# An attention and mixture-of-experts block: three of four batches routed during attention, and 8 instead of 65 fills of the routed rows

## The chip, the cores and the metric

The kernel runs on one core of a Trainium2 chip. The time is that of the device in microseconds (us), from a run of the whole program; each of its engines (PE or TensorE, DVE or VectorE, ACT or ScalarE, POOL or GpSimd, SP or SyncE) works through a queue of its own, and waits on semaphores for the others. Transfers are started from SP's queue and, for rows at addresses that are data, from POOL's.

## The reference

x has 4 batches of 1024 rows of 128 values. Its modulation (scale, shift and gate of each batch, from a small vector c) is left out here.

```
h = layernorm(x) * (1 + ca) + sa
x = x + ga * attention(h)                      # 16 heads of 8 values, softmax over 1024 keys
h = layernorm(x) * (1 + cb) + sb
gates = (h @ gate_w + gate_b) / temperature    # 8 experts
weights, indices = top_k(gates, 2); weights = softmax(weights)
e(h) = gelu(h @ W1[e] + b1[e]) @ W2[e] + b2[e] # 128 -> 512 -> 128
x = x + gb * sum over the two chosen e of weight * e(h)
```

## The kernel before

P = 128 partitions. Rows stand in 8 groups g of 512 (two to a batch, KG = 2), each in 4 tiles of 128 (GT = 4).

**Attention** takes 64 heads, n = 8i + s, in the order of batches, 16 to each. For a head TensorE makes each score twice. scores_for_max (L1263), two heads ahead, puts query rows against 1024 keys in two PSUM banks, and DVE's reduce_max (L955) takes the row maximum: 8 such tiles a head (qt or kt = 0 to 7), two pairs of banks in turn. split_max on POOL (L527) cuts the maxima into three bf16 parts, transpose_shift on PE (L1291), at step j = 6 of 16 of the next head, turns them, ScalarE copies them, and SP stores them into the query stack as three more rows of the contraction. Then scores (L1280) gives shifted scores in one bank of three in turn, ScalarE's exp (L764) makes probabilities from them, two to each kt, and pv (L1308) sums them with v and a column of ones. Every second head, at kt = 5, transpose_out (L1297) turns the sums of two heads and DVE (row_sums, normalise) divides by the row sums into o_all.

**Output work inside attention.** In iterations i = 2 to 7 of 8 heads, group i - 2 is finished: POOL stages it (stage_out L625), PE turns it at s = 3 (features_first L1331), ScalarE copies, PE projects it at s = 5 (project_out L1339), DVE adds the residual (L976) and at s = 7 the four row statistics (L882). Groups 6 and 7 are done behind attention.

**Routing** stands behind attention, for all 8 groups one after the other. DVE makes the modulated rows (h2_rows L1014), PE turns them (h2_columns L1396) and gives gate logits (router L1407); DVE chooses the two best experts of each of 512 rows and counts (choose L1045); PE ranks the rows within an expert by triangular and all-ones matmuls (ranks L1416); DVE makes destinations (positions L1082); POOL sends each row, with weight and number, to its two places in rows_dram (L658): 8 transfers of 128 rows of 520 B a group. row_buf is a ring of four groups, so h2_rows and positions wait for sends of four groups before. Each expert has N = 4096 places in rows_dram. All places are filled with empty rows in advance: 65 transfers from no_rows by SP (clear_rows L374), one a head inside attention.

**Expert units.** The totals give a list of 23 units of 512 rows of one expert (L1111 to L1124). SP loads rows and weights of each unit (L433 to L455), PE runs up and down, DVE and ScalarE split values in a high and a low part, POOL sends the weighted rows back (L662), and the last stage adds.

The order on every engine is the order in which the code is written. SP's, behind attention, is this, with row_of and expert_of reading unit_at:

```
for step in range(-4, UNITS):
    for load, u in ((load_x, step + 4), (load_w1, step + 3), (load_w2, step + 2)):
        if 0 <= u < UNITS:
            load(u)
```

Of the kernel before, what the change touches and what calls it, by code (L numbers as in the profile page):

```python
# [26 lines left out]
def adaln_block(nc, x_d, wq_d, bq_d, wk_d, bk_d, wv_d, bv_d, wo_d, bo_d,  # L27
# [22 lines left out]
    LATE = (NG - KG) * GT  # L50
# [19 lines left out]
    SHIFT_AT, OUT_AT, AO_AT = 6, 5, 11  # L70
    AO_SLOTS = (3, 7)
    OUT_SLOTS = (0, 1, 2, 4, 5, 6)
# [5 lines left out]
    with ctx:  # L78
# [39 lines left out]
        iota_e = sb("iota_e", [P, E])  # L118
# [11 lines left out]
        e_first = sb("e_first", [P, GT, E])  # L130
# [5 lines left out]
        lg = sb("lg", [P, GT, E])  # L136
        eight_v = sb("eight_v", [P, GT, 8])
        eight_i = sb("eight_i", [P, GT, 8], U32)
        top_f = sb("top_f", [P, 2, GT])
        hot = sb("hot", [P, 2, GT, E])  # L140
        chosen = sb("chosen", [P, KG, GT, E], BF16)
        tally = sb("tally", [P, 2, E], BF16)
        tally_g = sb("tally_g", [P, E])
        gap = sb("gap", [P, KG, 3, GT])
        rank = sb("rank", [P, GT, E])
        rank_k = sb("rank_k", [P, 2, GT, E])
        pos_f = sb("pos_f", [P, 2, GT])
        pos = sb("pos", [P, KG, 2, GT], U32)
# [5 lines left out]
        unit_at = sb("unit_at", [P, 2], I32)  # L154

# [59 lines left out]
        def st_place(s, j):  # L215
            return (2 * SLOTS + 1) * s + j + (j >= SHIFT_AT) + (s > AO_SLOTS[0]) + (s in AO_SLOTS and j >= AO_AT)

        def st_bank(s, j):
            return bank(st_place(s, j) % SBANKS)

        def shift_bank(s):
            return bank((st_place(s, SHIFT_AT) - 1) % SBANKS)[0:NPART * QT, 0:P // 2].bitcast(BF16)

        def ao_bank(s):
            return bank((st_place(s, AO_AT) - 1) % SBANKS)

        def mx_place(s, qt):
            return QT * s + sum(x < s for x in OUT_SLOTS) + qt + (s in OUT_SLOTS and qt >= OUT_AT)

        def mx_bank(s, qt):  # L230
            return MBANK + 2 * (mx_place(s, qt) % 2)

        def out_bank(s):
            return MBANK + 2 * ((mx_place(s, OUT_AT) - 1) % 2)
# [3 lines left out]
        rows_dram = nc.dram_tensor("rows_dram", (E * N + BLK, ROW), F32, kind="Internal").ap()  # L238
# [21 lines left out]
        st_ready, exp_done, mx_ready, mx_free, k_chain, k_second, nmax_split, nmaxT_ready, nmaxT_evac = (  # L260
            sem(n) for n in ("st_ready", "exp_done", "mx_ready", "mx_free", "k_chain", "k_second", "nmax_split", "nmaxT_ready", "nmaxT_evac"))
        pv_done, pv_evac, oT_ready, rsum_ready, o_done, v_staged = (
            sem(n) for n in ("pv_done", "pv_evac", "oT_ready", "rsum_ready", "o_done", "v_staged"))
        o_staged, xg_ready, ao_ready, ao_evac, y_mm, x2_ready = (
            sem(n) for n in ("o_staged", "xg_ready", "ao_ready", "ao_evac", "y_mm", "x2_ready"))
        modB_mm, modB_copied, modB_ready, rows_made, x2T_ready, h2_ready, g_mm = (
            sem(n) for n in ("modB_mm", "modB_copied", "modB_ready", "rows_made", "x2T_ready", "h2_ready", "g_mm"))
        h2_copied, logit_gap, gap_exp, wts_ready, chosen_ready, tally_done, rank_mm, pos_ready = (
# [30 lines left out]
        def _(sp):  # L299
# [64 lines left out]
            def store_shift(m_count, s):  # L364
                sp.wait_ge(nmaxT_evac, 1 + m_count)
                sp.dma_start(q_stack[rows_of(s, ROWS, KROWS), place(s), :], nmaxT[:, s, :]).then_inc(shift_loaded[s], 16)

            for s in range(AHEAD - 1):
                store_shift(s + 1, s)
# [1160 lines left out]
```

## Time and profile before

| | us |
|---|---|
| median of 3 runs (lowest, highest) | 1052.32 (1052.18, 1052.8) |
| the profiled execution's own time | 1047.57 |
| its span, first to last instruction | 1045.8 |
| busy in the span: PE, DVE, ACT, POOL | 870.6, 854.5, 726.6, 335.7 |

The profile is of one execution. Busy times are of the whole span; PEld is the weight load of TensorE, which overlaps its matmuls. In a timeline a row is one instruction or several alike that follow each other: start, time from the first's start to the last's end, engine, line of the kernel, operation, out<-in, shape, count, and in brackets how long the engine had been idle before it and for what. SPq is SP's queue issuing a transfer.

### The profile page before, as it was taken

What the parts mean: (1) busy time and instruction counts of PE and PEld (TensorE: products, weight loads), DVE (VectorE), ACT (ScalarE), POOL (GpSimd) and SP (SyncE); (2) the same over time, 40 slices, a digit from 0 to 9 for tenths busy, and PEclk for the clock granted to TensorE, in tenths of its full rate; (3) what the DMA queues carried; (4) which work ended last, traced back from release to release, by engine and by line L of the source; (5) the groups of instructions that cost most, each with busy time, mean ns of one, the idle gap of its engine ahead of it and who ended that gap; (6) DMA issues with size and microseconds to landing.
All of it is one profiled execution on the core that took longest, in us unless ns stands there. A gap on an engine that the chain in (4) does not pass through costs nothing.

```text
span 1045.8 us, 21222 instructions
## 1 busy us (share of the span) xinstructions
PE 870.6 (83%) x7543; PEld 367.1 (35%) x7543; DVE 854.5 (82%) x1320; ACT 726.6 (69%) x1393; POOL 335.7 (32%) x673
## 2 busy tenths in 40 slices
PE   4669999999999999999999999999533129999970
PEld 3421222222232232232222222222332117888850
DVE  6999999999999999999999999995465315777755
ACT  2735889888888888888898888888311026777740
POOL 4451331021112103113112103104167722666670
PEclk9976999999999999999999999999855558999995
DMA  3341032113113112212212212101011136777726
GB/s 112 128 145 56 22 115 101 38 51 110 48 43 113 52 38 92 67 49 83 74 52 78 68 51 91 64 33 63 1 39 52 51 114 191 237 243 236 240 89 241
DMA packets 56373, 98.51 MB, mean 94 GB/s; under 512 B 12500, under 2 KB 23567, under 8 KB 56272
## 3 DMA queue, kind: packets, MB, share of 16 engines
q1 hardware_dynamic: 51280, 88.71, 25.9%
q0 software_dynamic: 4992, 8.48, 2.3%
q8 instruction: 60, 0.98, 0.4%
q14 instruction: 41, 0.34, 0.1%
HBM read 54.19 MB, written 44.39 MB: 94 GB/s over the span
## 4 chain that ended last, share of the span: by engine, by line
PE 51%; ACT 22%; DVE 10%; issue 7%; POOL 5%; DMA 3%; DVEq 1%; SPq 0%; POOLq 0%; ACTq 0%
ACT probs L764 21%; PE psum L1318 16%; PE psum L1287 15%; PE psum L1467 6%; PE psum L1479 5%; POOL rows_dram L658 4%; DVE nmax L957 4%; PE psum L1275 3%; PE psum L1304 2%; DMA rows_dram<-row_buf,pos 1%; PE psum L1456 1%; POOL y_dram L667 1%; ACT pv_sb L740 1%; PE psum L1489 1%; PE psum L1344 1%
## 5 line engine op out<-in xcount | busy, mean ns | idle before, releaser
L957 DVE TENSOR_REDUCE nmax<-psum 128x1 f32<-128x1024 f32 x512 | 593.4, 1217 | 35.3 <-PE psum L1275 32.1
L764 ACT ACTIVATE probs<-psum 128x512 f32<-128x512 f32 x1024 | 554.3, 594 | 82.9 <-PE psum L1287 77.5
L1275 PE MATMUL psum<-k_stack,q_stack 48*128 48x512 bf16 x1024 | 330.1, 391 | 13.1 <-DVE nmax L957 10.3
L1287 PE MATMUL psum<-q_stack,k_stack 51*128 51x512 bf16 x1024 | 327.2, 385 | 14.4 <-ACT probs L764 6.5
L1318 PE MATMUL psum<-probs,v_stage 128*32 128x256 f32 x4096 | 328.3, 392 | 1.1
L532 POOL CAST nmax_p<-nmax 128x8 bf16<-128x8 f32 x64 | 12.2, 191 | 504.7 <-DVE nmax L957 504.7
L1318 PEld LDWEIGHTS psum<-probs,v_stage 128*32 128x32 f32 x4096 | 81.5, 108 | 200.1 <-ACT probs L764 144.5
L1287 PEld LDWEIGHTS psum<-q_stack,k_stack 51*128 51x128 bf16 x1024 | 70.2, 93 | 226.9 <-ACT probs L764 147.4
L667 POOL DMA_INDIRECT y_dram<-y_rows,unit_to x92 | 98.7, 1072 | 77.7 <-DVE y_rows L1154 55.6
L1136 DVE TENSOR_TENSOR hid_hl<-hid,hid_hl 128x512 fp32r<-128x512 f32 x92 | 63.7, 692 | 42.1 <-ACT hid_hl L810 40.5
L1275 PEld LDWEIGHTS psum<-k_stack,q_stack 48*128 48x128 bf16 x1024 | 66.4, 94 | 35.4 <-DVE nmax L957 25.6
L1467 PE MATMUL psum<-xuT,w1u 128*128 128x512 f32 x276 | 72.4, 413 | 5.3 <-DMA w1u<-w_dram 2.7
L1479 PE MATMUL psum<-hid_hl,w2u 128*128 128x512 f32 x276 | 70.3, 404 | 0.0
L658 POOL DMA_INDIRECT rows_dram<-row_buf,pos x64 | 62.2, 972 | 25.2 <-issue 15.5
L808 ACT ACTIVATE hid<-psum,w1u 128x512 f32<-128x512 f32 x92 | 60.9, 690 | 6.3 <-PE psum L1467 5.9
L1467 PEld LDWEIGHTS psum<-xuT,w1u 128*128 128x128 f32 x276 | 54.5, 199 | 19.3 <-DMA w1u<-w_dram 3.4
L1479 PEld LDWEIGHTS psum<-hid_hl,w2u 128*128 128x128 f32 x276 | 50.4, 189 | 10.5
L1403 PE MATMUL psum<-ident,row_buf 128*128 128x128 f32 x32 | 8.9, 433 | 45.4 <-DVE row_buf L1028 45.4
L818 ACT ACTIVATE yT<-psum,w2u 128x512 f32<-128x512 f32 x23 | 15.9, 689 | 36.2 <-PE psum L1479 36.2
L1456 PE MATMUL psum<-ident,xu 128*128 128x128 f32 x92 | 14.7, 285 | 30.6 <-DMA xu<-rows_dram 30.6
L799 ACT ACTIVATE xuT<-psum 128x512 fp32r<-128x512 f32 x23 | 13.8, 598 | 37.7 <-PE psum L1456 35.5
L1142 DVE TENSOR_TENSOR xuT<-psum,xuT 128x512 fp32r<-128x512 f32 x23 | 15.9, 691 | 25.8 <-ACT xuT L799 25.5
(176 smaller groups left out, 737.1 us busy)
## 6 DMA issues: line engine op xcount, KB each, us to landing
rows_dram<-no_rows SPq DMA_DIRECT2D x65, 260.0 KB, 2.1
w1u<-w_dram SPq DMA_DIRECT2D x23, 514.0 KB, 4.6
w2u<-w_dram SPq DMA_DIRECT2D x23, 512.5 KB, 5.1
xu<-rows_dram SPq DMA_DIRECT2D x23, 260.0 KB, 2.7
w_dram<-w_parts SPq DMA_DIRECT2D x8, 514.0 KB, 3.9
w_dram<-w_parts SPq DMA_DIRECT2D x8, 512.5 KB, 5.4
w_raw<-in_L_ffn_W SPq DMA_DIRECT2D x16, 256.0 KB, 3.1
y_in<-y_dram SPq DMA_DIRECT2D x8, 512.0 KB, 6.8
```

The lines of the kernel that those rows point to most:

```text
L658: nc.gpsimd.indirect_dma_start(rows_dram, bass.IndirectOffsetOnAxis(ap=pos[:, k, n, t:t + 1], axis=0), row_buf[:, r, n, t, :], None).then_ ...
L667: nc.gpsimd.indirect_dma_start(y_dram, bass.IndirectOffsetOnAxis(ap=unit_to[:, u, t:t + 1], axis=0), y_rows[:, q, t, :], None, bounds_chec ...
L764: nc.scalar.activation(probs[:, kt % RING, half * 512:(half + 1) * 512], st_bank(s, j), ACT.Exp, scale=SCALE).then_inc(exp_done, 1)
L808: ins = nc.scalar.activation(hid[:, fc, :], bank(fc), ACT.Gelu, bias=bias)
L957: nc.vector.tensor_reduce(nmax[:, s, qt:qt + 1], bank(mx_bank((s - AHEAD) % SLOTS, qt), 2), AX.X, ALU.max, negate=True).then_inc(mx_free, 1)
L1136: nc.vector.tensor_tensor(low, hid[:, fc, :], high.bitcast(F32), ALU.subtract).then_inc(low_done, 1)
L1275: ins = mm(bank(at + half), q_stack[rows_of(s, 0, ROWS), place(s), qt * P:(qt + 1) * P], k_stack[rows_of(s, 0, ROWS), place(s), half * 512 ...
L1287: mm(st_bank(s, j), k_stack[rows_of(s, 0, KROWS), place(s), kt * P:(kt + 1) * P], q_stack[rows_of(s, 0, KROWS), place(s), half * 512:(half ...
L1318: last = mm(bank(PV)[32 * j:32 * j + 32, 0:PVW], v_stage[:, s, kt, :], probs[:, kt % RING, j * PVW:(j + 1) * PVW], start=kt == 0 and s % 2 ...
L1456: ins = nc.tensor.transpose(bank(6)[:, t * P:(t + 1) * P], xu[:, q, t, 0:D], ident[:, :])
L1467: ins = mm(bank(fc), w1u[:, q, a * F + fc * P:a * F + (fc + 1) * P], xuT[:, q, b, :], start=j == 0, stop=j == 2)
L1479: ins = mm(bank(4), w2u[:, q, a * F + fc * P:a * F + (fc + 1) * P], hid_hl[:, q, b, fc, :], start=fc + j == 0, stop=fc == FC - 1 and j == 2)
```

## The change

- The placement of extra work in attention is in two tables (score_extra, max_extra), keyed by head and step, from which banks and all semaphore counts are numbered in order. Loops run over n = 0 to 63.
- While the 16 heads of batch r + 1 run (h = 0 to 15), batch r (r = 0, 1, 2) is finished, both of its groups together: staged at h = 0, turned at h = 1 and 2, projected at 2 and 3, with residual and statistics there; moments at h = 4 on DVE; POOL makes the inverse deviations and the modulated rows (before, DVE and ScalarE) behind the splits of h = 4 and 5; PE turns them at 6 and 7; logits at 8; DVE chooses at 9 and 10, 8 tiles at a time, one small step behind each reduce; ranks by two matmuls of 64 columns at 11, positions at the end of 11; POOL sends 4 x 4 transfers a batch behind the splits of h = 11 to 14. Logits and ranks go from PSUM to SBUF through ScalarE.
- Batch 3 goes the same way behind attention, with its rows made by DVE.
- Each expert has REGION = N + 512 places. SP fills one block for the places that hold no unit (E * REGION), inside attention, and behind the totals 8 blocks of 512 rows, each from the end of an expert's rows (ends_at). The loads of the first weights go ahead of the waits for fills and sends.
- POOL's split of the weights moves from s = 5 to s = 1 (but for i = 0), its add of the bias from s = 6 to s = 2, one staging of v from s = 4 to s = 6.

```
-    SHIFT_AT, OUT_AT, AO_AT = 6, 5, 11
-    AO_SLOTS = (3, 7)
-    OUT_SLOTS = (0, 1, 2, 4, 5, 6)
+    SHIFT_AT, OUT_AT = 6, 5
+    REGION = N + BLK
...
+        for r in range(EARLY):
+            h = H * (r + 1)
+            score_extra[h + 1, 11], score_extra[h + 2, 11] = ("turn", KG * r), ("turn", KG * r + 1)
+            max_extra[h + 2, 2], max_extra[h + 3, 2] = ("project", KG * r), ("project", KG * r + 1)
+            score_extra[h + 6, 11], score_extra[h + 7, 11] = ("columns", KG * r), ("columns", KG * r + 1)
+            score_extra[h + 8, 11], score_extra[h + 11, 2] = ("logits", r), ("ranks", r)
...
-                    if not first:
-                        clear_rows(SLOTS * (i - 1) + s)
...
+                if n == 4:
+                    sp.wait_ge(no_rows_made, 1)
+                    clear_rows(E * REGION)
...
-            for r in range(ROW_RING):
-                sp.wait_ge(rows_sent[r], NG // ROW_RING * 2 * GT * 16)
             sp.wait_ge(w_stored, 32 * (E + 1))
+            sp.wait_ge(ends_ready, 1)
+            for e in range(E):
+                clear_rows(sp.value_load(ends_at[0:1, e:e + 1], min_val=0, max_val=E * REGION))
             sp.wait_ge(units_ready, 1)
...
+            load_w1(0)
+            load_w2(0)
+            load_w1(1)
+            sp.wait_ge(rows_cleared, (E + 1) * 16)
+            for r in range(ROW_RING):
+                sp.wait_ge(rows_sent[r], NG // ROW_RING * 2 * GT * 16)
             for step in range(-4, UNITS):
...
+            for n in range(HEADS):
+                i, s, r, h = n // SLOTS, n % SLOTS, n // H - 1, n % H
+                if s == 0:
+                    stage_v(i, 1, RING + QT * SLOTS * i)
+                if n + AHEAD < HEADS:
+                    split_max(n + AHEAD, (n + AHEAD) % SLOTS)
+                if s == (1 if i else 5):
+                    split_weights(i)
+                if s == 2:
+                    add_bias(i)
...
+                if r >= 0:
+                    if h == 0:
+                        for g in (KG * r, KG * r + 1):
+                            stage_out(g)
+                    if h == 4:
+                        rstd_of(2 + r, slice(PT * r, PT * r + PT))
+                        pool.wait_ge(rstd_ready, 3 + r)
+                    if h in (4, 5):
+                        rows_made_here(KG * r + h - 4)
+                    if 11 <= h <= 14:
+                        send_rows(KG * r + (h - 11) // 2, (h - 11) % 2)
...
+                mm(at, before[:, :], chosen[:, :, :].rearrange("p e t -> p (e t)"), start=True, stop=False)
+                mm(at, ones_b[:, :], counts[:, r % 2, :, :].rearrange("p e t -> p (e t)"),
+                   start=False, stop=True).then_inc(score_ready, 1)
```

**Where instructions move.** DVE before, heads 20 to 23, around the first group finished there (L957 the reduce, L964 and L970 the output rows of two heads):

```order
L970 TENSOR_TENSOR o_all<-psum,rsum 128x128
L957 TENSOR_REDUCE nmax<-psum 128x1 x8
L981 TENSOR_TENSOR x_sb<-psum,x_sb 128x512
L957 TENSOR_REDUCE nmax<-psum 128x1 x8
L964 RECIPROCAL rsum<-psum 128x16
L970 TENSOR_TENSOR o_all<-psum,rsum 128x128
L957 TENSOR_REDUCE nmax<-psum 128x1 x8
L884 BN_STATS stats<-x_sb 128x6
```

DVE now, from the head h = 8 of the first routed batch on (L1032 is the reduce):

```order
L1041 TENSOR_TENSOR o_all<-psum,rsum 128x128
L1032 TENSOR_REDUCE nmax<-psum 128x1 x4
L1085 TENSOR_TENSOR lg<-lg_raw,gbiasB 128x64
L1032 TENSOR_REDUCE nmax<-psum 128x1
L1092 TENSOR_SCALAR lg<-lg,rtemp 128x64
L1032 TENSOR_REDUCE nmax<-psum 128x1
L1097 MAX eight_v<-lg 128x8 x4
L1032 TENSOR_REDUCE nmax<-psum 128x1
L1097 MAX eight_v<-lg 128x8 x4
L1032 TENSOR_REDUCE nmax<-psum 128x1
L1102 TENSOR_TENSOR gap<-eight_v 128x8
```

The choosing, behind attention before, stands between reduces, one piece behind each. POOL now, at h = 11 to 12 of a batch (L565 to L573 are split_max):

```order
L565 CAST nmax_p<-nmax 128x8
L567 TENSOR_TENSOR nmax_r<-nmax,nmax_p 128x8
L569 CAST nmax_p<-nmax_r 128x8
L571 TENSOR_TENSOR nmax_r<-nmax_r,nmax_p 128x8
L573 CAST nmax_p<-nmax_r 128x8
L690 DMA rows_dram<-row_buf,pos 37376x130 x4
L565 CAST nmax_p<-nmax 128x8
```

Before, these sends stood in blocks of eight behind attention:

```order
L500 TENSOR_SCALAR vareps<-var 128x8
L502 TENSOR_TENSOR rstd<-vareps,mhalf 128x8
L652 COPY row_buf<-dest 128x8
L658 DMA rows_dram<-row_buf,pos 33280x130 x8
L652 COPY row_buf<-dest 128x8
```

The next head's split now waits behind four sends.

## Rows read from the trace of the kernel before

**Rows 1.** Windows: length, busy PE, PEld, DVE, ACT, POOL; clock, DMA share, GB/s
```profile
86.00:740.00 654.00, 632.86 (x6372) 184.56 (x6368) 598.55 (x596) 568.18 (x1125) 132.40 (x452) 0.99 0.20 66
740.00:849.00 109.00, 29.51 (x233) 27.45 (x233) 55.33 (x305) 11.56 (x26) 67.12 (x76) 0.55 0.12 40
```

**Rows 2.** Timeline of POOL: the first and the last send of rows (start us, us)
```profile
763.71 1.24 POOL L658 DMA_INDIRECT rows_dram<-row_buf,pos  x1 [6.19 <-DVE pos L1101]
...
845.53 0.96 POOL L658 DMA_INDIRECT rows_dram<-row_buf,pos  x1 [0.30 <-issue]
```

**Rows 3.** Timeline of all engines: the start of the expert units
```profile
849.08 1.50 SPq L438 DMA_DIRECT2D xu<-rows_dram  x2
...
853.71 0.69 DVE L1142 TENSOR_TENSOR xuT<-psum,xuT 128x512 fp32r<-128x512 f32 x1 [23.45 <-ACT xuT L799]
...
855.35 0.34 SPq L438 DMA_DIRECT2D xu<-rows_dram  x1
...
855.72 2.50 PE L1467 MATMUL psum<-xuT,w1u 128*128 128x512 f32 x5 [2.68 <-DMA w1u<-w_dram]
856.45 0.34 SPq L443 DMA_DIRECT2D w1u<-w_dram  x1
```

**Rows 4.** Timeline of all engines: from the last attention output to the first positions
```profile
741.21 1.83 DVE L1023 SCALAR_TENSOR_TENSOR h_t<-x_sb,mean,scB 128x128 f32<-128x128 f32 x4
741.36 1.28 POOL L636 COPY qf<-o_all 128x512 f32<-128x512 f32 x2 [8.40 <-DVE o_all L970]
...
744.25 1.14 DVE L1023 SCALAR_TENSOR_TENSOR h_t<-x_sb,mean,scB 128x128 f32<-128x128 f32 x4
...
747.53 1.92 PE L1335 MATMUL psum<-ident,qf 128*128 128x128 f32 x8
...
749.37 2.41 PE L1344 MATMUL psum<-wo_ga,kf 128*128 128x128 f32 x16
...
751.62 0.96 PE L1412 MATMUL psum<-gate_w,hT 128*128 128x8 f32 x8
...
755.37 0.19 DVE L1049 TENSOR_TENSOR lg<-psum,gbiasB 128x32 f32<-128x32 f32 x1
...
755.67 1.70 POOL L502 TENSOR_TENSOR rstd<-vareps,mhalf 128x8 f32<-128x8 f32 x1
...
757.97 0.17 DVE L1077 CAST tally<-tally_g 128x8 bf16<-128x8 f32 x1
...
761.63 1.85 PE L1412 MATMUL psum<-gate_w,hT 128*128 128x8 f32 x8
```

**Rows 5.** Timeline of DVE: eight-reduce runs in a quiet stretch of attention
```profile
196.60 9.33 DVE L957 TENSOR_REDUCE nmax<-psum 128x1 f32<-128x1024 f32 x8 [0.18 <-PE psum L1275]
...
236.96 9.42 DVE L957 TENSOR_REDUCE nmax<-psum 128x1 f32<-128x1024 f32 x8 [0.18 <-PE psum L1275]
```

**Rows 6.** Timeline of DVE: the same where one group is projected in eight heads
```profile
400.15 9.33 DVE L957 TENSOR_REDUCE nmax<-psum 128x1 f32<-128x1024 f32 x8 [0.18 <-PE psum L1275]
...
410.78 0.28 DVE L884 BATCH_NORM_STATS2 stats<-x_sb 128x6 f32<-128x128 f32 x1
...
412.10 0.28 DVE L884 BATCH_NORM_STATS2 stats<-x_sb 128x6 f32<-128x128 f32 x1
...
481.75 3.49 DVE L957 TENSOR_REDUCE nmax<-psum 128x1 f32<-128x1024 f32 x3 [0.18 <-PE psum L1275]
```

**Rows 7.** Timeline of POOL: the shift's split, its first and last of five operations
```profile
433.80 0.19 POOL L532 CAST nmax_p<-nmax 128x8 bf16<-128x8 f32 x1 [8.76 <-DVE nmax L957]
...
434.88 0.19 POOL L540 CAST nmax_p<-nmax_r 128x8 bf16<-128x8 f32 x1
```

**Rows 8.** Timeline of PE: the transpose that waits for this split
```profile
436.23 0.22 PE L1293 MATMUL psum<-ident_b,nmax_p 128*24 128x128 bf16 x1
```

**Rows 9.** POOL's line 614, the weights' split: ns min/median/max, first and last start
```profile
L614 POOL TENSOR_TENSOR w_parts<-w_raw,w_parts x16: 1270/1272/1278, 151.2 to 723.3; 128x512 fp32r<-128x512 f32 x16
```

**Rows 10.** Section 5 of the page: the sends inside the expert units
```profile
L667 POOL DMA_INDIRECT y_dram<-y_rows,unit_to x92 | 98.7, 1072 | 77.7 <-DVE y_rows L1154 55.6
```

More of the change, by code:

```diff
@@ L213, in place @@
             return s // 4 * 2 + s % 2
[L215 to L228, printed above, removed]
@@ L846, in link, with mark, settled @@
                 dve.wait_ge(dve_chain, chain[0])
-            for e in range(E):
-                last = nc.vector.memset(iota_e[:, e:e + 1], float(e))
+            def mark(ins):
+                chain[0] += 1
+                ins.then_inc(dve_chain, 1)
+            def settled():
+                dve.wait_ge(dve_chain, chain[0])
             def silu():
@@ L1011, in _ @@
-            for i in range(ITERS):
-                attention(i, first=i == 0, last=i == ITERS - 1, outs=i >= KG)
-            def h2_rows(g):
+                    reduce_max(m, qt)
+            for n in range(HEADS):
+                for kt in range(QT):
+                    if (n, kt) in max_extra:
+                        kind, which = max_extra[n, kt]
+                        if kind == "out":
+                            out_rows(which)
+                        else:
+                            residual(which)
+                    if n + AHEAD < HEADS:
+                        reduce_max(n + AHEAD, kt)
+                    if n >= H:
+                        route(n // H - 1, n % H, kt)
@@ L1103, in _ @@
-            for g in range(NG):
-                choose(g)
-                if g + KG < NG:
-                    if g + KG == NG - KG:
-                        dve.wait_ge(rstd_ready, 4)
-                    h2_rows(g + KG)
-                positions(g)
-            dve.wait_ge(totals_mm, 1)
+                last.then_inc(last_rows_made, 1)
+            r = B - 1
+            for g in (NG - 2, NG - 1):
+                residual(g)
+                stats_of(g, range(GT))
+            halves_joined(r)
@@ L1323, in _ @@
+            SCORE_EXTRA = {"shift": transpose_shift, "turn": turn_out, "columns": turn_rows, "logits": router, "ranks": ranks}
+            MAX_EXTRA = {"out": transpose_out, "project": project_out}
             pe.wait_ge(stacks_cleared, 2)
@@ L1326, in _ @@
                     if m and qt == QT // 2:
[L1327 removed]
+                        transpose_shift(m - 1)
                     for half in range(2):
[L1329 to L1337 removed]
@@ new lines, in _ @@
+            for kt in range(QT - 2, QT):
+                pv(HEADS - 1, kt)
+            transpose_out(HEADS // 2 - 1)
+            pe.wait_ge(dest_made, 1)
+            for g in (NG - 2, NG - 1):
+                turn_out(g)
+            for g in (NG - 2, NG - 1):
+                project_out(g)
+            for g in (NG - 2, NG - 1):
+                turn_rows(g)
+            router(B - 1)
+            ranks(B - 1)
+            pe.wait_ge(score_read, score_at["totals",] + 1)
+            mm(score_bank("totals")[:, 0:E], ones_b[:, :], counts[:, (B - 1) % 2, :, PT - 1], start=True, stop=True)\
+              .then_inc(score_ready, 1)
```

947 lines of the change are left out of this document (508 added, 439 removed).

## The prediction

> **What bounds the kernel now.** I read the page's 40 slices first (where is the clock low, who is busy), then the windows by stage, the chain of waits, and the timeline at the seams. The windows show two kernels in one [rows 1]: from 86 to 740 us attention, with TensorE, VectorE and ScalarE busy for 633, 599 and 568 of 654 us at a granted clock of 0.99; from 740 to 849 a stretch where POOL alone is busy for more than half (67 of 109 us) and the clock is 0.55 (the 1.2 GHz level, after engines that waited). The last attention output is staged at 741.36 [rows 4], the first send of rows starts at 763.71, the last at 845.53 [rows 2], and SP's first load of routed rows at 849.08 [rows 3]. So the stretch is 22.35 + 81.82 + 3.55 = 107.7 us, and 63 steps between 64 sends take 1.30 us each: POOL's queue paces it, since DVE waits for sends and not the reverse. All of this is on the path, as the expert units need every row.
>
> In attention the pace is finer. A quiet four heads go from 196.60 to 236.96, 10.09 us a head [rows 5]. Eight reduces in a row take 9.33, so one each 1.16 us and 9.3 a head; with the output rows of each second head VectorE has some 0.5 us of spare a head. With one group's output work in eight heads (one projection, half of 2.41 us for two on PE [rows 4], a residual, four statistics) these take 81.60 [rows 6], against 8 x 10.09 = 80.7: **0.9 us a group**. The statistics show how spare absorbs: 0.28 each, but a reduce plus one takes 1.32 against 1.16, 0.16 more.
>
> **The tail, term by term.** 48 of 64 sends leave it. What is left for the last batch, from 741.36 on:
> - Staging 0.64 for the first group (half of 1.28), a hand-off of 0.1, and transposes to projection 1.84 (747.53 to 749.37): 2.6. PE no longer turns other rows ahead of these.
> - Projection's start to the end of the inverse deviations, 749.37 to 757.37: 8.0, as now. At 10.6.
> - The rows of two groups on DVE: four runs of 1.14 and gaps, 4.6; then transposes and copy of the second, 1.84 as above. At 17.0.
> - Router for both groups: 2 x 1.85 = 3.7 at the low clock [rows 4], 1.9 at the high one. I take 3.7, since the clock was low by 761, and 0.3 for the new copy through ScalarE. At 21.0.
> - Choosing: 755.37 to 758.14, 2.8, for four tiles. Eight tiles in one pass: only the top-8 and index operations double, so between 2.8 and 5.6; I take 4.1. Ranks by two matmuls, copy and four small operations: 2.1. Hand-off to POOL 0.6 (0.1 to 1.2). At 27.8.
> - Sixteen sends: 15 x 1.30 less two address copies, 19.3. Eight fills and three weight loads now run beside them; SP issues one each 1.10 us (855.35 to 856.45) [rows 3], so eleven are out 12 us after the totals, before the sends end: hidden, and without this cover they would add their 12 us. For queues they share I add 0.8 (0 to 3).
> - Last send to first load: 3.55.
>
> Sum 51.5, against 107.7: **56.2 saved**. With weights there early, unit 0 starts when its low parts are made (853.71 + 0.69 = 854.40) and not at 855.72 [rows 3]: **1.3** more. The table load of ScalarE and what follows stay. By the ends of these terms, 52 to 61 saved.
>
> **What attention pays**, three times (batches 0 to 2, each during the next one's 16 heads; h counts those):
> - Router, 16 matmuls between two halves of a tile at h = 8: 2 x 0.96 = 1.9 at the high clock [rows 4]. The projection of 1.2 with all that goes with it cost 0.9, so part is hidden: 1.5 (1.2 to 1.9).
> - Choosing, weights, positions on DVE at h = 9 to 11: 4.1 + 1.8 = 5.9 if all adds, 3.9 if each of 20 places gives back 0.1 as the statistics do. Spare of three heads 1.5, and PE's two banks let DVE be some 0.5 late. So 1.9 to 4.4; I take 3.3.
> - Seven moment operations at h = 4, 0.17 to 0.2 each: 1.3 less spare: 0.5 (0 to 1.3).
> - Two more sets of transposes with copies (h = 6, 7): 0.3 (0 to 1.2). Both groups' output work in neighbouring heads instead of apart: 0.4 (0 to 1.2).
> - DVE beside POOL. Four row operations that take 1.14 alone (744.25) took 1.83 beside a POOL copy (741.21) [rows 4], 0.69 more. At h = 10 the weights' split on POOL falls on DVE's one-hot, choosing and scan: 1.0 (0 to 2).
>
> The Trainium skill ("SBUF — State Buffer", section "SBUF: two separate sides") states it harder: the two engines share a port pair under an exclusive lock, and whichever comes second blocks for the other's whole instruction. By that rule four DVE operations could each stand behind a 128x512 POOL operation, 4 x 1.27 = 5.1 a batch [rows 9] and not 1.0, which makes 12 us more and 1028; the 0.69 agrees in kind.
>
> Sum 7.0 a batch, **21.0 in all** (13 to 33). The fills of 65 blocks that leave SP in attention cost nothing now, as no wait there names them; POOL makes the rows in slack (below).
>
> **Total:** -56.2 - 1.3 + 21.0 = -36.5. The profiled execution took 1047.6 (span 1045.8), 4.7 under the median of 1052.3; so 1011.1 profiled, and a median of **1016 us**.
>
> **Rivals.**
> - *Nothing is absorbed.* DVE and PE have no real spare where the operations land: 5.9 + 1.3 + 1.9 + 1.2 + 1.2 = 11.5 a batch, 34.5 in all, 1029. For it: reduces stand back to back in runs of eight. Against it: statistics cost 0.16 for 0.28.
> - *Nearly all is absorbed.* 3 us a batch, the router and some of h = 9: 9 in all, 1004. For it: ScalarE and PE wait at each shift. Against it: the 0.9 of one group.
> - *POOL late, and the whole slower.* The split of the shift takes 1.27 (433.80 to 435.07) [rows 7] and PE wants it at 436.23 [rows 8], 1.16 later. So POOL may do 10.1 - 1.27 + 1.16 = 10.0 us of other work a head. Inverse deviations and rows at h = 4 need about 8 (2.0, a 128x512 pass with two operands 1.27 [rows 9], a copy 0.64, and four passes of 128x128), four sends 5.1. If a send beside a busy DVE took over 2.5 us, PE would wait in 12 heads; at 3.3 us the 36.5 are spent and the change is slower, at 3.6 by 14 us: 1066. Against it: the sends of the expert units, beside a busy DVE, have a mean of 1.07 [rows 10].
> - *The fills come last.* Should a fill land only after the sends, the unit's first load waits; each us of that is on the path, some 8 us, 1024.
>
> The Trainium skill has a rule for the third, in the same section's note on "the DVE blocks DMA trap": while VectorE runs an operation that takes both ports, GpSimd can't write its descriptors. By it, sends stretch; the 1.07 against 0.96 is all that these rows show of it.
>
> **How the numbers follow.** Forecast 0.73; nothing absorbed 0.12; nearly all absorbed 0.08; fills last 0.03; POOL late and slower 0.04 (of this, 0.01 no change). The forecast's own ends, tail 52 to 61 and attention 13 to 33, are not reached together; with the second and third case the range is 1003 to 1030, which leaves out under 2 in 10. A measurement of this kernel tells about 0.2% (2 us) from no change. Faster 0.96, same 0.01, slower 0.03.
>
> **What would show it.** Twelve bursts of four POOL sends inside attention at about 1.3 us each, then sixteen at the end; about 28 us from the last staging to the first of those, 19 to 20 for them, one SP row of the unit's load 3.5 behind the last. A batch of 16 heads with routing should take about 7 us more than one without; the excess should sit at h = 8 to 11, with PE waiting for reduces there, and ScalarE idle. POOL's split should never be what the shift's transpose waits for. I am wrong if the tail keeps over 60 us, if attention grows by under 13 or over 33, or if a load waits for a fill.

## The result, and the profile after

The changed kernel takes **1002.3 us** (1000.8 to 1004.0, four runs), the kernel before on the same chip 1052.3: ratio 0.9527, 95% interval 0.9508 to 0.9545. The forecast was 1016 with a range from 1003 to 1030. The sign and most of the size came; the time is 0.7 us below the range. The profiled execution took 1000.8 (span 999.0).

The windows by stage, as in [rows 1]: attention and the tail that follows it.
```profile
86.00:754.50 668.50, 652.26 (x6456) 195.58 (x6457) 612.99 (x732) 574.26 (x1140) 219.05 (x556) 0.99 0.14 44
754.50:804.30 49.80, 9.59 (x54) 7.90 (x52) 15.77 (x82) 4.02 (x9) 18.91 (x22) 0.57 0.29 97
```
Attention now ends at 755 rather than 741, the tail at 804 rather than 849. POOL works 219 us inside attention (132 before), PE 652 of 668.5.

POOL's timeline, to be read beside [rows 2]: two of the 48 sends inside attention, then the first and the last of the sixteen behind it.
```profile
737.48 0.96 POOL L690 DMA_INDIRECT rows_dram<-row_buf,pos  x1 [0.30 <-issue]
738.75 0.96 POOL L690 DMA_INDIRECT rows_dram<-row_buf,pos  x1 [0.30 <-issue]
...
782.09 1.11 POOL L690 DMA_INDIRECT rows_dram<-row_buf,pos  x1 [17.03 <-DVE pos L1177]
...
801.18 0.96 POOL L690 DMA_INDIRECT rows_dram<-row_buf,pos  x1 [0.31 <-issue]
```
The pitch, from one send's start to the next, is 1.27 us beside busy engines (738.75 - 737.48) and behind attention (801.18 - 782.09 = 19.09 for fifteen steps, 1.27 each).

The tail in the timeline of all engines, to be read beside [rows 4]:
```profile
755.48 1.16 POOL L636 COPY qf<-o_all 128x512 f32<-128x512 f32 x2 [9.46 <-DVE o_all L1041]
...
757.55 2.02 PE L1515 MATMUL psum<-wo_ga,kf 128*128 128x128 f32 x16 [0.20 <-issue]
...
763.38 1.68 POOL L535 TENSOR_TENSOR rstd<-vareps,mhalf 128x8 f32<-128x8 f32 x1
765.09 1.14 DVE L1251 SCALAR_TENSOR_TENSOR h_t<-x_sb,mean,scB 128x128 f32<-128x128 f32 x4 [2.22 <-POOL rstd L535]
...
771.68 2.21 PEld L1537 LDWEIGHTS psum<-gate_w,hT 128*128 128x128 f32 x10 [1.09 <-ACT hT L816]
...
775.55 0.23 DVE L1085 TENSOR_TENSOR lg<-lg_raw,gbiasB 128x64 f32<-128x64 f32 x1 [5.73 <-ACT lg_raw L821]
...
778.09 0.17 DVE L1112 CAST top_f<-eight_i 128x16 f32<-128x16 uint32 x1
778.30 0.36 DVE L1117 TENSOR_TENSOR hot<-e_number,top_f 128x64 f32<-128x64 f32 x2
...
779.56 0.24 PE L1546 MATMUL psum<-chosen,before 128*128 128x64 bf16 x1 [4.30 <-DVE counts L1137]
...
781.14 0.17 DVE L1177 CAST pos<-pos_f 128x16 uint32<-128x16 f32 x1
...
782.49 1.48 SPq L409 DMA_DIRECT2D rows_dram<-no_rows  x2
```
From staging (755.48) to projection 2.1, to the end of the inverse deviations (765.06) 7.5, rows and columns to 771.68, router 3.6, choice to 779.5, positions to 781.3, first send at 782.09: 26.6 us, forecast 27.8. Then 19.1 of sends and 3.1 to the first load: 48.8 in all, forecast 51.5. So the tail gives **58.9 us** (forecast 56.2).

The start of the units, to be read beside [rows 3]:
```profile
804.32 1.44 SPq L465 DMA_DIRECT2D xu<-rows_dram  x2
...
809.61 2.47 PE L1613 MATMUL psum<-xuT,w1u 128*128 128x512 f32 x5 [1.50 <-DVE xuT L1324]
...
817.36 2.34 PE L1613 MATMUL psum<-xuT,w1u 128*128 128x512 f32 x9 [2.67 <-issue]
...
823.89 2.15 PEld L1613 LDWEIGHTS psum<-xuT,w1u 128*128 128x128 f32 x10 [0.67 <-DMA w1u<-w_dram]
```
The first rise starts 5.29 us behind the load, 6.64 before: 1.35 less, forecast 1.3. The third starts 19.57 behind it, 23.36 before; most of the difference is the second rise, 3.04 us against 5.46, at a clock that was back sooner in this execution. Of the 3.8 us that the third rise is sooner, 1.75 are lost again later in the units. The sum of the two traces is 14.1 (the end of attention: 13.1 of growth and 1.1 of a later start, rounded) - 58.9 - 3.8 + 1.8 = -46.8, from a span of 1045.8 to 999.0; the medians differ by 50.0.

The windows of attention by pairs of heads, each from one write of o_all to the next (columns as in [rows 1]); the first is quiet, the other six carry a batch's output work, router, choice and ranks:
```profile
214.30:233.90 19.60, 19.17 (x201) 5.42 (x198) 18.86 (x19) 17.65 (x35) 1.93 (x10) 1.00 0.08 22
253.60:274.70 21.10, 20.92 (x212) 6.86 (x209) 19.78 (x21) 18.41 (x37) 6.96 (x18) 1.00 0.10 31
274.70:297.10 22.40, 21.71 (x212) 7.22 (x212) 21.30 (x33) 18.30 (x37) 3.59 (x14) 1.00 0.07 19
297.10:316.70 19.60, 19.17 (x199) 5.41 (x196) 18.86 (x18) 17.50 (x35) 14.41 (x26) 1.00 0.08 22
316.70:337.70 21.00, 20.61 (x208) 6.40 (x206) 18.95 (x18) 18.78 (x37) 5.18 (x17) 1.00 0.26 87
337.70:362.40 24.70, 23.44 (x217) 8.00 (x216) 22.48 (x51) 18.49 (x38) 5.87 (x16) 1.00 0.09 26
362.40:382.70 20.30, 19.93 (x202) 5.82 (x200) 19.79 (x26) 17.54 (x36) 6.80 (x18) 1.00 0.10 28
```
A quiet pair takes 19.60 us, with PE busy 19.2 and VectorE 18.9 of them. The kernel before alternates 19.89 and 20.47. The moments on VectorE stand in the third of these windows:
```profile
291.76 0.16 DVE L1062 TENSOR_TENSOR mean<-stats 128x8 f32<-128x8 f32 x1
```
A batch costs 1.53 + 2.84 (transposes, projections, residuals, statistics and moments), 0.02 (POOL's rows), 1.39 (columns), 5.13 (router and choice), 0.79 (the rest of the choice, ranks, positions; 0.09 of it in a pair not shown) = 11.7 us over quiet pairs. Three batches make 35; yet attention, from its first to its last output, grew by 13.1 us. That is the riddle: the added work costs more than the growth. The output work in it the old kernel does as well; the rest needs another reason.

### The profile page after: what moved, and what is told of

Read it like the earlier page. It is cut to its first block, busy times and chain, and to the rows that moved or that the text cites. A ratio compares the mean times of both kernels' runs of the same rounds, so it can differ in the third digit from the quotient of the medians.

```text
span 999.0 us, 20819 instructions
## 1 busy us (share of the span) xinstructions
PE 870.2 (87%) x7443; PEld 357.5 (36%) x7443; DVE 825.7 (83%) x1223; ACT 725.6 (73%) x1391; POOL 373.4 (37%) x723
## 4 chain that ended last, share of the span: by engine, by line
PE 52%; DVE 18%; ACT 18%; issue 5%; POOL 3%; DMA 3%; DVEq 1%; SPq 0%; POOLq 0%; ACTq 0%
PE psum L1477 16%; ACT probs L851 16%; PE psum L1463 15%; DVE nmax L1032 11%; PE psum L1613 6%; PE psum L1625 5%; PE psum L1452 2%; PE psum L1496 2%; POOL rows_dram L690 1%; DMA w1u<-w_dram 1%; POOL y_dram L736 1%; PE psum L1602 1%; PE psum L1537 1%; DVE stats L958 1%; PE psum L1515 1%
## 5 line engine op out<-in xcount | busy, mean ns | idle before, releaser
L1032 DVE TENSOR_REDUCE nmax<-psum 128x1 f32<-128x1024 f32 x512 | 596.1, 1215 | 33.4 <-PE psum L1452 31.1
L565 POOL CAST nmax_p<-nmax 128x8 bf16<-128x8 f32 x64 | 12.1, 190 | 410.0 <-DVE nmax L1032 410.0
L690 POOL DMA_INDIRECT rows_dram<-row_buf,pos x64 | 62.5, 976 | 38.5 <-issue 21.4
L1613 PE MATMUL psum<-xuT,w1u 128*128 128x512 f32 x276 | 70.2, 404 | 5.1 <-issue 3.0
L870 ACT ACTIVATE xuT<-psum 128x512 fp32r<-128x512 f32 x23 | 13.7, 598 | 30.4 <-PE psum L1602 28.0
L881 ACT ACTIVATE hid_hl<-psum,w1u 128x512 fp32r<-128x512 f32 x46 | 31.7, 688 | 0.0
```

Of the source, the lines that this page charges most:

```text
L690: nc.gpsimd.indirect_dma_start(rows_dram, bass.IndirectOffsetOnAxis(ap=pos[:, pair % 2, n, at:at + 1], axis=0), row_buf[:, r, n, t, :], No ...
L881: ins = nc.scalar.activation(hid_hl[:, q, 0, fc, :], bank(fc), ACT.Gelu, bias=bias)
L1032: nc.vector.tensor_reduce(nmax[:, m % SLOTS, qt:qt + 1], both, AX.X, ALU.max, negate=True).then_inc(max_read, 1)
L1613: ins = mm(bank(fc), w1u[:, q, a * F + fc * P:a * F + (fc + 1) * P], xuT[:, q, b, :], start=j == 0, stop=j == 2)
```

## Experiments

Each ratio is to the kernel before on the same chip. "Attention" is the time from the first write of o_all to the last; in two profiles of the kernel before it is 625.7 both times.

### The bank numbering (theory A against theory B)

Comparing the quiet pairs drew my eye to a part of the diff for which the forecast had no term. The numbering before goes by the slot (head modulo 8) and reserves a place for each extra item a slot may have. Where nothing stands (maximum banks at step 5 of slot 1, and of 5 in early iterations; score banks at half-tile 11 of slot 7, and of 3) the place is skipped: the next tile lands in the bank of the one just before it, or one bank early of three, and PE waits. The new table counts only what stands.

Four kernels. The changed one with the skipped places:
```diff
                 if (n, qt) in max_extra:
                     max_at[max_extra[n, qt]] = len(max_at)
+                elif n % 4 == 1 and qt == OUT_AT:
+                    max_holes.append(len(max_at))
...
-            return bank(score_at[name] % SBANKS)
+            return bank(score_items[score_at[name]] % SBANKS)
```
(score_items are the places with n % 4 == 3 and j == 11 skipped; PE waits for what stood three places back, in the maximum banks two.)

> The changed kernel with the skipped places of the old bank numbering put back: a place is skipped in the two maximum banks at step 5 of every fourth head (where nothing is transposed or projected), and one in the three score banks at half-tile 11 of every fourth head, so that PE waits there for the item just before. Theory A (the faster quiet pace of attention, 19.60 us a pair of heads against 20.18, comes from the numbering without such holes): quiet pairs go back to alternate 19.9 and 20.5, and the time rises by 32 x 0.58 = about 18 us, to 1018 to 1022. Theory B (it comes from the fills that left attention, or from POOL's moved work): quiet pairs stay at 19.60 and the time within 2 us of 1002.3. All else (sends, tail) unchanged in both.

Measured: 1022.2 us, ratio 0.9714 (0.9681 to 0.9747). Attention 659.7 us against 638.7. The writes of o_all in VectorE's timeline:
```profile
157.13 0.29 DVE L1060 TENSOR_TENSOR o_all<-psum,rsum 128x128 f32<-128x128 f32 x1
...
177.03 0.29 DVE L1060 TENSOR_TENSOR o_all<-psum,rsum 128x128 f32<-128x128 f32 x1
...
197.49 0.29 DVE L1060 TENSOR_TENSOR o_all<-psum,rsum 128x128 f32<-128x128 f32 x1
```
19.90 and 20.46, before's pace. Of the 21.0 us by which this attention is longer, 5.8 are falls of the clock that the changed kernel's trace has not (see below); 15.2 are left for the skipped places. The group of PE's products for the maxima over two pairs, in the kernel before and here, and the single wait, in PE's timeline:
```profile
L1275 PE MATMUL psum<-k_stack,q_stack 48*128 48x512 bf16 x65 | 20.6, 382 | 0.5 <-DVE nmax L957 0.5
L1471 PE MATMUL psum<-k_stack,q_stack 48*128 48x512 bf16 x65 | 20.5, 382 | 0.5 <-DVE nmax L1051 0.5
...
186.88 0.39 PE L1471 MATMUL psum<-k_stack,q_stack 48*128 48x512 bf16 x1 [0.49 <-DVE nmax L1051]
```
0.5 us of idle in both, released by VectorE's reduce of the tile just before; in the changed kernel this group has 0.0 idle.

With the maximum banks alone:

> The changed kernel with the skipped place in the maximum banks alone (step 5 of every fourth head). Under theory A this is the half of the effect that PE pays when a tile for the maxima must wait for DVE's read of the tile just before it: before's pairs of heads alternate 19.89 and 20.47, 0.29 and 0.87 above 19.60, and the pair with the larger value need not be this one; I expect 5 to 14 us more than the changed kernel, so 1007 to 1016, and the rest of theory A's 18 us for the score banks. Theory B: within 2 us of 1002.3.

Measured: 1016.5 us, ratio 0.9671 (0.9643 to 0.9698). Pairs are 19.60 and 20.46: one skipped place in the maximum banks costs 0.87 us in every second pair, one in the score banks 0.29 in each other. The named wait is 0.49 of the 0.87; the rest lies in no wait that the profile names. The time is 0.5 us above what I expected.

The same fills as before, inside attention again:
```diff
+                for k in ([n - SLOTS] if n >= SLOTS else ...):
+                    sp.dma_start(spare_dram[k * BLK:(k + 1) * BLK, :]..., no_rows...).then_inc(spare_filled, 16)
                 if s == 7:
                     store_weights(i)
```

> The changed kernel with 65 more fills of 512 rows, issued by SP inside attention at the places where the kernel before issued its 65, into a part of DRAM that nothing reads; the 9 real fills stay as they are. Theory A: the fills did not set the pace of attention, quiet pairs stay at 19.60 us and the time within 2 us of 1002.3. Theory B (fills in attention cost the pace, through the DMA queues or SP): quiet pairs go to 20.2 and the time to about 1020. In both, the tail from the last head is unchanged within 1 us.

Measured: 1004.4 us, ratio 0.9549 (0.9516 to 0.9582), quiet pairs 19.60 but for one of 20.02. The time is 2.1 us above the changed kernel's, just past my 2, and this trace has 5.8 us of falls of the clock against 1.5. The fills never set the pace: theory B falls. (The changed kernel has nine fills: eight behind the totals and one inside attention.)

The kernel before, numbered without skipped places:
```diff
-        def mx_place(s, qt):
-            return QT * s + sum(x < s for x in OUT_SLOTS) + qt + (s in OUT_SLOTS and qt >= OUT_AT)
+        def mx_place(n, qt):
+            return QT * n + qt + sum(out_at(x) for x in range(n)) + (n >= 0 and out_at(n) and qt >= OUT_AT)
```

> The kernel before with nothing changed but its bank numbering: places are counted only where an item really stands, so no place is skipped at step 5 of heads 1 and 5 of eight or at half-tile 11 of heads 3 and 7 of eight. Theory A: quiet pairs go from 19.89/20.47 to 19.60 us, the time falls by about 16 to 19 us, to 1033 to 1036. Theory B: no change within 2 us of 1052.3.

Measured: 1037.2 us, ratio 0.9869 (0.9845 to 0.9893), so 11 to 16 us less. Attention is 616.1, **9.6 less**; quiet pairs take 19.60:
```profile
156.66 0.29 DVE L976 TENSOR_TENSOR o_all<-psum,rsum 128x128 f32<-128x128 f32 x1
...
176.25 0.29 DVE L976 TENSOR_TENSOR o_all<-psum,rsum 128x128 f32<-128x128 f32 x1
...
195.94 0.29 DVE L976 TENSOR_TENSOR o_all<-psum,rsum 128x128 f32<-128x128 f32 x1
```
I expected 16 to 19. The 0.58 a pair holds for quiet pairs only; in before's heads with output work those waits had also served as its cover (81.6 us per eight heads before, 80.8 now). What the times give beyond the 9.6, some 2 to 7 us, stays open. In the changed kernel the same places cost 15.2, so what a skipped place costs depends on the work beside it.

### POOL's split beside VectorE's choice
```diff
-                if s == (1 if i else 5):
+                if s == 5:
                     split_weights(i)
```

> The changed kernel with POOL's split of an expert's weights moved from the second head of eight (where it runs beside DVE's choice at head 10 of a routed batch: 1.25 and 2.5 us of POOL work, with the cast to top_f at 0.61 us against 0.17 in the tail and the two one-hot products at 0.91 against 0.36) to the sixth. Theory 1 (the two engines hold each other up where they meet): those DVE instructions go back to 0.17 and 0.36 us, the pair of heads that holds the choice falls from 24.7 to about 23.7, and the time by about 3 us, to 999. Theory 2 (exclusive for as long as POOL works, 5.1 us a batch, as the lock of the Trainium skill's page 'SBUF — State Buffer', section 'SBUF: two separate sides', would have it): the time falls by up to 15 us, to 987.

Measured: 1002.0 us, ratio 0.9526 (0.9483 to 0.9569). VectorE's groups in the pair with the choice, of the changed kernel and then of this one:
```profile
L1117 DVE TENSOR_TENSOR hot<-e_number,top_f 128x64 f32<-128x64 f32 x2 | 0.9, 494 | 0.0
L1112 DVE CAST top_f<-eight_i 128x16 f32<-128x16 uint32 x1 | 0.6, 608 | 0.0
```
```profile
L1117 DVE TENSOR_TENSOR hot<-e_number,top_f 128x64 f32<-128x64 f32 x2 | 0.3, 208 | 0.0
```
The one-hot products go from 494 to 208 ns, and the pair from 24.73 to 23.64. Theory 1 has the size, 1.1 a batch. The changed kernel's timelines of POOL and VectorE at this place show how it comes about:
```profile
355.74 0.64 POOL L645 CAST w_parts<-w_raw 128x512 fp32r<-128x512 f32 x1
355.80 0.61 DVE L1112 CAST top_f<-eight_i 128x16 f32<-128x16 uint32 x1
356.33 1.21 DVE L1032 TENSOR_REDUCE nmax<-psum 128x1 f32<-128x1024 f32 x1
356.46 1.28 POOL L647 TENSOR_TENSOR w_parts<-w_raw,w_parts 128x512 fp32r<-128x512 f32 x1
```
VectorE's cast ends at 356.41, 0.03 us behind the end of POOL's at 356.38; the two one-hot products and the sum behind them each end 0.08 us behind the end of the POOL operation that they met (357.83 for 357.74, 358.38 for 358.30, 359.72 for 359.64). The same stands in the other two batches. So these operations are held until POOL's ends, while the reduces out of PSUM keep their 1.21 us beside it. What theory 2 had wrong is how long they are held: each comes up when POOL is well into its operation, and the four together lose 1.1 us, not four times 1.27. 0.4 of the 1.1 comes back in the pair where the columns are made (20.99 to 21.4), and the time, which I expected at 999, can't tell the rest from nothing.

### The choice spread out
```diff
-            score_extra[h + 8, 11], score_extra[h + 11, 2] = ("logits", r), ("ranks", r)
+            score_extra[h + 8, 11], score_extra[h + 12, 11] = ("logits", r), ("ranks", r)
...
+                elif h in range(9, 14) and kt % 2 == 0:
+                    CHOICE[(h - 9) * 4 + kt // 2](r)
```

> The changed kernel with the choice of batches 0 to 2 spread out: one of its twenty DVE steps at every second step of heads 9 to 13 after the batch, not at every step of heads 9 and 10 and the last four of 11; the rank products at half-tile 11 of head 12 and the sends at heads 13 to 15. Quiet pairs of heads keep DVE busy 18.86 of 19.60 us, so each pair has 0.75 us that nothing uses. Theory 1 (the choice costs because 3.6 us of DVE work stand in one pair): the pair falls from 24.7 to about 22 (the router's 2.0 us of PE stay, since PE is busy 19.17 of 19.60), the next two gain some 0.7 each, and the time falls by 4 to 7 us, to 995 to 998. Theory 2 (every added instruction is paid in full wherever it stands): the work only moves, the sum over a batch stays at 168.5 us and the time at 1002 (up to 2 us more if the last batch's sends end later than attention).

Measured: 998.8 us, ratio 0.9485 (0.9443 to 0.9527). Attention 634.2 against 638.7. The pair goes from 24.73 to 22.6, the one behind it from 20.30 to 19.95, and two later ones grow by 0.5 and 0.6. Theory 1 has the way; over a batch the eight pairs sum to 167.1 us against 168.5, and the time is 0.8 us above what it gave.

### Weights late, fills twice
```diff
-            load_w1(0)
-            load_w2(0)
-            load_w1(1)
             sp.wait_ge(rows_cleared, (E + 1) * 16)
```

> The changed kernel with the weights of the first two units loaded where the kernel before loaded them, in turn with the rows after the last send, not while the sends run. Forecast's theory: the first unit's rise waits 1.3 us for w1 again, so its start is 6.6 us after the load of the rows rather than 5.3; and nothing else: 1003.6. Rival (the earlier weights also brought the TensorE clock back sooner, 0.78 against 0.59 over the first 20 us of the units, and so made the 3.8 us that the first two units are shorter): the second rise takes 5.4 us rather than 3.0 and the time is 1006.

Measured: 1003.1 us, ratio 0.954 (0.9515 to 0.9564). SP's load is at 809.65; PE's rises of units 0 and 1:
```profile
816.60 2.50 PE L1610 MATMUL psum<-xuT,w1u 128*128 128x512 f32 x5 [3.07 <-DMA w1u<-w_dram]
...
824.38 2.47 PE L1610 MATMUL psum<-xuT,w1u 128*128 128x512 f32 x5 [2.62 <-issue]
```
6.95 us behind the load, against 5.29: 1.7. The second rise takes 5.46; but it does so in the next kernel too, whose weights are early, and 3.04 in the changed kernel. The gap between the two rises is the same (7.78 and 7.75). The clock in this early stretch is not settled by one trace. Over the 20 us behind the first load it is 0.65 to 0.78 in nine of the ten traces of kernels with early weights (0.60 with doubled fills), and 0.59 to 0.62 in the four with late ones, the three traces of the kernel before, as it was or renumbered, among them; the second rise takes 3.0 us in three of the ten, 4.3 to 4.6 in six and 5.46 in one, against 5.46 in three and 4.59 in one of the four. So the wait for w1 is shown, and the rival's sooner clock is borne out in the traces without its reason being shown. In the time neither stands out: 1003.1 against 1002.3.

Now the changed kernel with eight more fills behind its eight at the end:
```diff
+            for e in range(E):
+                sp.dma_start(spare_dram[e * BLK:(e + 1) * BLK, :]..., no_rows...).then_inc(spare_filled, 16)
             sp.wait_ge(units_ready, 1)
```

> The changed kernel with eight more fills behind its eight at the end, of the same size and into DRAM that nothing reads. The eight take SP 8.73 us from 782.49 and the last of the sixteen sends is issued at 801.18, so there are 10 us less the three weight loads (4 us) of cover. If the fills cost nothing only because the sends cover them: the sends keep their pitch of 1.27 us, SP ends some 9 us later, at 805 to 806 before the first load of rows rather than 804.3, and the time rises by 1 to 4 us, to 1003 to 1006. Rival (fills and sends share the DMA engines and slow each other): the sends' pitch grows to over 1.35 us or the wait for the last of them from 3.1 to over 5 us, and the time rises by more than 6 us.

Measured: 1006.1 us, ratio 0.9576 (0.9541 to 0.9612). SP's queue:
```profile
783.25 8.76 SPq L410 DMA_DIRECT2D rows_dram<-no_rows  x8
792.05 5.83 SPq L454 DMA_DIRECT2D spare_dram<-no_rows  x8
799.53 0.36 SPq L474 DMA_DIRECT2D w1u<-w_dram  x1
...
808.54 1.44 SPq L469 DMA_DIRECT2D xu<-rows_dram  x2
```
The sends keep their pitch (782.85 to 801.97) and SP is free at 802.7, but the first load comes 6.6 us behind the last send, not 3.1. I had the size (3.4 us) and not the way: SP isn't late, the landing is, which is the rival's sign. Nor are the fills themselves what the last send meets: the last of them has landed by 801.69, before that send starts. But they put off the three loads of weights by 7.4 us (792.13 to 799.53), and these land from 803.49 to 807.52; the last send lands at 807.74. The windows behind it, here and in the changed kernel (the last two columns are DMA share and GB/s):
```profile
802.00:806.00 4.00, 0.00 (x0) 0.00 (x0) 0.00 (x0) 0.00 (x0) 0.93 (x1) 0.50 0.95 325
801.00:804.00 3.00, 0.00 (x0) 0.00 (x0) 0.00 (x0) 0.00 (x0) 0.96 (x1) 0.50 0.13 44
```
The DMA engines are busy to 0.95 here, and to 0.13 there. So what the cover holds is fills and weights together: eight fills and three loads fit beside sixteen sends, sixteen fills and three loads don't. In the tail of the run with 65 spare fills, where the loads of weights start at 795.95 to 798.58, sends started from 796 to 799 take 4.8 to 5.0 us to land, and the last one, at 805.12, 2.3. So it is read from these landings, and not from a run of its own, that the weights hold the last send.

### The clock behind the router, and a faster version

In single pairs with the router the sum was not 24.7 but 26.2. The windows of such a pair in the changed kernel, of 2 us each from the router on (column PEclk):
```profile
506.30:508.50 2.20, 2.20 (x19) 1.96 (x18) 0.20 (x1) 0.75 (x2) 0.00 (x0) 1.00 0.34 98
508.50:510.50 2.00, 2.00 (x22) 0.47 (x20) 1.69 (x2) 1.53 (x4) 0.00 (x0) 0.72 0.00 0
510.50:512.50 2.00, 2.00 (x20) 0.33 (x12) 1.25 (x2) 1.11 (x3) 0.00 (x0) 0.50 0.00 0
512.50:514.50 2.00, 2.00 (x24) 0.40 (x16) 1.69 (x2) 1.32 (x4) 0.90 (x5) 0.93 0.17 49
```
The granted clock is 1.00 during the router's sixteen recorded products of eight columns (2 us, mostly weight loads), then 0.5, the 1.2 GHz level, for some 3 us (509.4 to 512.8): 1.5 us lost. Among 27 routed batches in the nine traces with the router in one piece, twelve have it in this pair, from 0.4 to 1.7 us behind the router's last recorded product; one of the twelve lasts 6.8 us and costs 2.8. Four more falls in these traces stand behind the choice and cost 2.9 to 4.3 us each. Together this is 3.7 us a trace, 2.1 of them behind the router. Two kernels and the changed one beside them:

> The changed kernel once more, as the measure for the two runs beside it: 1000 to 1004 us, quiet pairs of heads at 19.60 us, the first send of the last batch 26.6 us after attention's end. The pair of heads that holds router and choice takes 24.7 us with the clock at full speed throughout, or 26.2 where the granted clock falls to 0.50 for some 4 us right behind the router's sixteen small products.

Measured: 1002.0 us, ratio 0.9546 (0.9523 to 0.9569); pairs of 24.74, 27.56 and 26.23; the middle one is the fall of 6.8 us.

```diff
-            score_extra[h + 8, 11], ... = ("logits", r), ...
+            score_extra[h + 7, 13], score_extra[h + 8, 3] = ("logits", r, 0), ("logits", r, 1)
+            score_extra[h + 8, 9], score_extra[h + 8, 13] = ("logits", r, 2), ("logits", r, 3)
```

> The changed kernel with the router of batches 0 to 2 in four pieces (half-tiles 13 of one head and 3, 9 and 13 of the next), each with its own score bank and its own small copy by ACT (0.2 us), not sixteen recorded matmuls at half-tile 11 of one head. Theory 1 (the router costs its 2.0 us of PE, which is busy 19.2 of 19.6 us in any pair, and beyond that the wait of ACT and DVE behind an unbroken 2 us, and a fall of the granted clock to 0.50 behind it in about one batch of three): the PE time stays, the clock stays at 1.00 in all three batches, the pair with the choice takes some 0.5 to 1 us less and never 26.2; in all 1.5 to 4 us less than the changed kernel. Theory 2 (the fall has nothing to do with the run of small matmuls): a 26.2 pair appears in these runs too, and the time is unchanged or 0.6 us longer (by 3 x 3 x 0.2 us of copies).

Measured: 998.3 us, ratio 0.9498 (0.9481 to 0.9516). The three pairs with the choice:
```profile
337.60:361.00 23.40, 22.14 (x206) 6.63 (x202) 22.61 (x53) 18.40 (x38) 5.87 (x16) 1.00 0.07 19
506.80:530.20 23.40, 22.13 (x205) 6.63 (x202) 22.64 (x52) 18.47 (x38) 5.88 (x16) 1.00 0.07 19
675.80:699.20 23.40, 22.14 (x205) 6.63 (x202) 22.65 (x52) 18.44 (x38) 5.87 (x16) 1.00 0.01 1
```
The clock is full in all three. But the two pairs that share the router now take 23.01 + 23.38 = 46.4 us, more than 20.99 + 24.73 = 45.7: the expected 0.5 to 1 us without falls didn't come, there is a loss of 0.7, three times. Attention is 639.3, against 637.3 for the changed kernel less its one fall. So by the traces the pieces cost some 2 us, and the falls behind the router that they would save are worth 2.1 on average. The 3.7 us between the medians on this chip (998.3 and 1002.0) are more than that, and stay open in part.

> Both together: the choice spread over heads 9 to 13 and the router in four pieces. If the two effects are separate they add: 3.4 us from the spreading and 1.5 to 4 from the pieces, so 995 to 997.5. If the spreading had gained its time from the stall behind the router, which is then gone, it is no better than the spread version alone, 998.8.

Measured: **996.5 us**, ratio 0.9491 (0.9468 to 0.9515), attention 634.7. It is the fastest median, but not told apart from the spread version, 0.9485 and 634.2. No fall in its three batches either: none of six in pieces, where a rate of twelve in 27 would give such a row by chance once in some thirty. That the cut prevents the fall is thus likely and not shown. Whether the two effects add, these runs don't tell.

### The kernel before, a second profile

> The kernel before once more, for a second profile of it. The forecast took 4.7 us between its profiled execution (1047.57) and the median to be lasting, and without the skipped places the old kernel's attention is 9.6 us shorter in the trace while the medians differ by 13.3. If the first profiled execution was merely a short one of a varying kernel, this one shows another value (1048 to 1053) with attention still alternating 19.89 and 20.47 us a pair, and the difference sits before the first or after the last pair, or in single pairs with a lower granted clock. If 4.7 us are lasting, this profile is again at 1047 to 1048 below a median of 1050 to 1052.

Measured: 1049.9 us, ratio 0.9992 (0.9977 to 1.0007), its profiled execution 1051.6 (span 1049.8) against 1047.6. Attention is 625.7 again, to the tenth; its first write of o_all is at 119.8, not 115.3. All of the difference lies ahead of it. In the twelve other traces that start is anywhere from 113.4 to 118.6.

## Why the prediction was wrong, and where it was right

**The step that failed** is in the part on what attention pays: it added 7.0 us a batch to a quiet pace that it held fixed. I read the eight reduces in a row [rows 5] as VectorE's pace with 0.5 us to spare, and never asked why two pairs of heads took different times. The pace was PE's, stopped once by a maximum bank and once by a score bank in four heads, and the diff's new table takes these stops away: 9.6 us in the kernel before, with no term. The changed kernel with the stops put back takes 1022.2 us, inside the range.

**The 7.0 itself** held better than its parts, if the new numbering is put first. Against the old kernel without skipped places, the changed attention is 638.7 - 616.1 = 22.6 us longer; less one fall of the clock (1.5), 21.1, which is 7.0 a batch. Of the parts: router, choice, positions and the meeting with POOL 5.9 (5.8 in the forecast); columns 1.4 (0.3: they are transposes, and PE is busy 19.2 of 19.6); both groups' output work together, with the moments, 0.3 less than the output work apart (0.9 more). Two errors cancelled there. With the skipped places in both kernels, which is what the forecast had before it, the same work costs more: 659.7 less 7.3 us of falls is 652.4, 26.7 more than 625.7 or 8.9 a batch, and the numbering is then worth 15.2. So that the 7.0 came out is in part luck; the two changes are not independent. The forecast's own sign for this part, growth under 13 us, only just failed to appear: attention grew by 13.1.

**The tail** gave 58.9 for 56.2: first send 1.2 sooner (staging 0.5, projection 0.5, rest), no price of fills in the sends (19.1 for 20.1), landing 3.1 for 3.55. **Early weights**: 1.35 and 1.7 measured, 1.3 forecast.

**The step to the median** took 4.7 us between before's profiled execution and its median as lasting. It isn't: the second profile lies 1.7 us above its median (1051.6 and 1049.9), and the two differ in when attention starts; the changed kernel's two lie 1.5 and 3.0 below.

The miss of 13.7: attention 6.9 (9.6 skipped places, less 1.6 more of routing and 1.1 of later start), tail 2.7, units 0.7, median 3.2; together 13.5, the rest rounding.

**The rivals.** "Nothing absorbed" (11.5 a batch) is what the pairs seem to say, 11.7 over quiet; but 4.6 of it is output work that the old kernel does as well. "Nearly all absorbed" gave 1004, nearest to the measured time, by a way that did not happen: the routing costs 7.0 a batch and not 3. "Fills last" did not occur: the last of the eight has landed by 794.33, and the last send starts at 801.18. "POOL late" neither: sends inside attention take 0.96 us. (Its sum slips by 3: at 3.6 us a send, 12 heads lose 4.4 each, 52.8 in all, which makes 1069 and not 1066.)

The meeting of VectorE and POOL was priced at 1.0 and measured at 1.1. The Trainium skill ("SBUF — State Buffer", section "SBUF: two separate sides") describes an exclusive lock on a shared port pair, by which the one that starts second is blocked until the first ends; the trace agrees, with VectorE's ends 0.03 to 0.08 us behind POOL's. The 5.1 us that the forecast worked out from it was an upper bound, four whole operations; the rests that VectorE really waited for come to 1.1. The Trainium skill's note on the "DVE blocks DMA" trap in the same section speaks of VectorE operations that take both ports. It left no mark on the sends: beside those inside attention VectorE runs almost only reduces out of PSUM, and they keep 0.96 us each and the pitch of 1.27.

## What to carry to other kernels

Ask of every regular pattern in a trace why it isn't smoother: two alternating values for equal work are a wait, and a rewritten table of buffers may remove it unannounced. A place reserved in a ring for an item that isn't there costs a buffer's depth at that point. Two engines that meet can hold each other up by the rest of one operation; read both timelines side by side before pricing it by whole operations. Before adding work beside a stage, take each engine's busy share in one quiet period: on an engine at 98% it was paid in full here (columns, 1.4 of 1.4), on one at 96% it paid to spread it (1.4 us a batch).

## What the runs showed of the hardware

Not foreseen: the granted clock falls from 1.00 to 0.50 for some 3 us behind 2 us of products of eight columns, in twelve of 27 cases, though PE is busy before, during and after; and in four cases (one of them 0.50 from 701 to 711 us in the kernel with late weights, 4.3 us lost) behind the choice, where PE had waited for VectorE. These falls (1.4 to 8.7 us a trace) and the start of attention (at 113 to 120 us) are what differs most between the traces; how much of the spread between the other executions they make is not shown.

A cast and products of VectorE that read SBUF, met by a POOL operation of 0.64 or 1.27 us, end 0.03 to 0.08 us behind it; reduces out of PSUM are not held up. A send's issue keeps its 1.27 us whatever SP moves beside it, but it lands later: 2.3 us after its start alone (before), 3.0 to 3.8 beside fills, 5.8 for the last one beside 1.5 MB of weights at a DMA share of 0.95.
